# A transformer layer on one core: another order of TensorE's work in the attention units, in the lead and at the end

## The edit

1. `ORDER`: the values carried over from the unit before stand one by one between loads, and pieces are spread otherwise. ScalarE's copy of the second sum (`take_sums(u - 1, 1)`) comes after the exponentials of slot 1 instead of slot 0. Unit 0, which has no values carried over, gets an order of its own.
2. Lead: the value projection of the second half of sequence 1 goes to banks 6 and 7 and no longer waits for the key copy; the last `EARLY` entry comes after all pieces; GpSimd does the first `split_top` ahead of the second half of `scale(3)` and of the `ramp` memsets.
3. End: the last step's down matmuls go to two banks, two tiles to each, and the add and the store are done in two halves, the stores from SyncE and ScalarE.

```diff
--- before.py
+++ after.py
@@ -73,9 +73,12 @@
 
 
 
-ORDER = "SPSPSSVVaVSSPPSSVSSSPVSSPSSPSSVSPSPSSVSPSVSPSSPVSSbSPSPSVSPSSVSSPSPSVSS"
+ORDER = "SPSSVSSVaPSSSPVSPSSVPSSSVSSPSPSSVSPVSSPSVPSbSSPSPSSVSSPSPSVSPSSVPSSSPVS"
 LATE = 3
 NB = 4
+
+
+FIRST_ORDER = "PSSPSSaSSPSPSVSSSPVSSPSSPSSVSPSPSSVSPSVSPSSPVSSbSPSPSVSPSSVSSPSPSVSS"
 
 
 
@@ -86,7 +89,9 @@
     out = []
     last = u == UNITS - 1
     seen = {"S": 0, "V": 0, "P": 0, "Q": 0}
-    for letter in LAST_ORDER if last else ORDER:
+    if not u:
+        seen["V"] = LATE
+    for letter in LAST_ORDER if last else ORDER if u else FIRST_ORDER:
         n = seen.get(letter, 0)
         seen[letter] = n + 1
         if letter == "S":
@@ -94,7 +99,7 @@
         elif letter == "V":
             if n >= LATE:
                 out.append(("values", u, n - LATE))
-            elif u:
+            else:
                 out.append(("values", u - 1, len(SLOTS) - LATE + n))
         elif letter == "a":
             out.append(("turn", u, 1))
@@ -128,7 +133,8 @@
     if n == NC0 + 2:
         LEAD.append(("turn", 0, 0))
     done, due = (AHEAD + -(-(len(EARLY) - AHEAD) * k // NP) for k in (n, n + 1))
-    LEAD += EARLY[done:due]
+    LEAD += EARLY[done:min(due, len(EARLY) - 1)]
+LEAD.append(EARLY[-1])
 ORDERS = [unit_order(u) for u in range(UNITS)]
 USES = [e for e in LEAD + [e for o in ORDERS for e in o] if e[0] in ("piece", "turn")]
 USE = {e: r for r, e in enumerate(USES)}
@@ -243,6 +249,8 @@
         BANK_V = 3
         BANKS_PROJ, BANK_TURN, BANK_GATE, BANK_UP, BANK_DOWN = (5, 6), 7, (0, 1), (2, 4), 3
 
+        LAST_DOWN = BANKS_PROJ[0]
+
         BANK_RANK, FIRST_RANK = BANK_GATE[0], BANK_UP[1]
 
         def wide(banks):
@@ -251,7 +259,7 @@
             return at.rearrange("p z (j c) -> p z j c", c=WIDE)
 
         def v_banks(b, h):
-            return (6, 7) if (b, h) in ((0, 1), (1, 0)) else (2, 3)
+            return (6, 7) if (b, h) in ((0, 1), (1, 0), (1, 1)) else (2, 3)
 
         def pair_banks(r):
             return slice(4 + 2 * (r % 2), 6 + 2 * (r % 2))
@@ -381,6 +389,12 @@
 
 
         FRONT = {"tanh": 25, "rank": 39, "turn": 39}
+
+        def store_last(eng, z):
+            eng.wait_ge(y_set, STEPS + z)
+            first = TILES - TPH + 2 * z
+            eng.dma_start(out_tiles[:, first:first + 2, :], y[:, 1, 2 * z:2 * z + 2, :]).then_inc(y_out[1], 16)
+
         block = ctx.enter_context(nc.Block())
 
         @block.sync
@@ -558,10 +572,12 @@
                     sp.wait_ge(inv_out, 16 * BATCH)
                 reload(n)
                 store(*divmod(n - 4, 2))
-            for n in range(STEPS - 2, STEPS + 1):
+            for n in range(STEPS - 2, STEPS):
                 store(*divmod(n - 1, 2))
+
+            store_last(sp, 0)
             for h in range(2):
-                sp.wait_ge(y_out[h], 16 * BATCH)
+                sp.wait_ge(y_out[h], 16 * (BATCH + h))
 
         @block.gpsimd
         def _(pool):
@@ -605,9 +621,9 @@
             load_first(g, 0, 1)
             rsqrt1(4, 2)
 
-            def scale(b):
+            def scale(b, halves=range(2)):
                 pool.wait_ge(rstd_set, b + 2)
-                for h in range(2):
+                for h in halves:
                     pool.wait_ge(turned[h], b)
                     for i in range(TPH):
                         n = 2 * b + h
@@ -628,7 +644,7 @@
 
             scale(2)
             rsqrt1(6, 2)
-            scale(3)
+            scale(3, range(1))
 
             def split_top(u, c):
                 pool.wait_ge(top_set, 2 * u + c + 1)
@@ -643,10 +659,8 @@
                 g.tensor_tensor(parts[:, :, 2, :, :], rest_of, parts[:, :, 1, :, :],
                                 ALU.subtract).then_inc(top_part_set, 1)
 
-            for e in range(EXPERTS):
-                last = g.memset(ramp[:, :, e:e + 1], float(EXPERTS - e))
-            last.then_inc(const_set, 2)
             split_top(0, 0)
+            scale(3, range(1, 2))
 
             def add_bo(i):
                 for j in range(TPH):
@@ -656,6 +670,9 @@
             take_rest(1, 0)
             take_parts(1, 0)
             split_top(0, 1)
+            for e in range(EXPERTS):
+                last = g.memset(ramp[:, :, e:e + 1], float(EXPERTS - e))
+            last.then_inc(const_set, 2)
             pool.wait_ge(bias_set, 1)
 
             def spare(u):
@@ -832,7 +849,7 @@
                                  ps[:, load_at(u, n) % 3, 0:heads * cols].rearrange("p (s t) -> p s t", s=heads),
                                  ACT.Exp, scale=SCALE).then_inc(exp_done, 1)
                     if n == SLOT_LOADS[i][-1]:
-                        if i == 0 and u:
+                        if i == 1 and u:
                             take_sums(u - 1, 1)
                         if i == LAST[0] + 2:
                             take_sums(u, 0)
@@ -882,6 +899,7 @@
                 if more:
                     copy_rank(n + 1, 1 - h)
                     copy_xs(n + 1, 1 - h)
+            store_last(act, 1)
 
         @block.vector
         def _(dve):
@@ -1114,7 +1132,14 @@
                 back(n4, 3)
                 if n + 2 <= STEPS:
                     residual(n + 2, b + 1, h)
-                finish(n, b, h)
+                if n < STEPS:
+                    finish(n, b, h)
+            for z in range(2):
+                dve.wait_ge(down_mm, STEPS + z)
+                hold(dve, y_out[h], b * 16)
+                tiles = slice(2 * z, 2 * z + 2)
+                v.tensor_tensor(y[:, h, tiles, :], ps[:, (BANK_DOWN, LAST_DOWN)[z], 2 * P * z:2 * P * (z + 1)]
+                                .rearrange("p (n f) -> p n f", n=2), x1_of(b, h)[:, tiles, :], ALU.add).then_inc(y_set, 1)
 
         @block.tensor
         def _(pe):
@@ -1140,7 +1165,7 @@
 
             def project_v(b, h):
                 pe.wait_ge(xn_t_set[h], b + 1)
-                if (b, h) != (1, 0):
+                if b != 1:
 
                     pe.wait_ge(qk_set[h], 2 * b + 2)
                 at = wide(v_banks(b, h))
@@ -1288,6 +1313,9 @@
                 last.then_inc(values_mm, 1)
 
             for e in LEAD:
+                if e == ("piece", 0, 1):
+
+                    pe.wait_ge(v_set[1], 2)
                 if e[0] in ("piece", "turn"):
                     use(e)
                 else:
@@ -1344,6 +1372,20 @@
                                   skip_group_check=True)
                 if prs[-1] == PAIRS - 1:
                     last.then_inc(down_mm, 1)
+
+            def last_down(n, n4):
+
+                hold(pe, y_set, n - 1)
+                for prs, tiles in (((0, 1), range(TPH)), ((2, 3), range(2)), ((2, 3), range(2, TPH))):
+                    pe.wait_ge(hidden_set, n4 + prs[-1] + 1)
+                    for pr in prs:
+                        for i in tiles:
+                            bank = BANK_DOWN if i < 2 else LAST_DOWN
+                            last = mm(ps[:, bank, i * P:(i + 1) * P], hidden[:, pr, i * P:(i + 1) * P],
+                                      w_d[:, pr, :], start=(pr == 0 and i % 2 == 0), stop=(pr == PAIRS - 1),
+                                      skip_group_check=True)
+                    if prs[-1] == PAIRS - 1:
+                        last.then_inc(down_mm, 1)
 
             def project_tile(n):
                 if n == 0:
@@ -1385,10 +1427,12 @@
                     project3(n + 2, h)
                 if n == 1:
                     pe.wait_ge(sum_set, 2 * UNITS)
+                if not more:
+                    last_down(n, n4)
+                    continue
                 down(n, n4, (0, 1))
-                if more:
-                    spread_rank(n + 1, 1 - h)
-                    turn_xs(n + 1, 1 - h)
+                spread_rank(n + 1, 1 - h)
+                turn_xs(n + 1, 1 - h)
                 down(n, n4, (2, 3))
```

## What the kernel has to compute

```python
def layer(x):
    h = layernorm(x)
    q, k, v = h @ Wq.T + bq, h @ Wk.T + bk, h @ Wv.T + bv       # split in 16 heads of 8
    scores = einsum("bhqd,bhkd->bhqk", q, k) / sqrt(8)
    attn = softmax(where(causal, scores, NEG))
    x = x + einsum("bhqk,bhkd->bhqd", attn, v) @ Wo.T + bo
    h = layernorm(x)
    logits = h @ gate_w.T
    sel, rw = argmax(logits), sigmoid(max(logits))
    out = 0
    for e in range(8):
        xs = h * (rw * (sel == e))
        out += (xs @ w_up[e].T) * silu(xs @ w_gate[e].T) @ w_down[e].T
    return x + out
```

## Baseline

| | before |
|---|---|
| measured, median of three | 518.72 us |
| profiled execution, its own time | 516.74 us |
| its span | 515.0 us |
| TensorE busy | 491.0 us (95%) |
| VectorE busy | 442.9 us (86%) |
| ScalarE busy | 375.8 us (73%) |
| GpSimd busy | 226.6 us (44%) |
| chain that ended last | PE 62%, DVE 28%, POOL 4%, ACT 3% |

### Profiler output for the unedited kernel

One profiled execution on the slowest core, in us unless ns is written; L12 is line 12 of the kernel. 1 busy time (PEld: TensorE's weight loads), 2 busy tenths in 40 slices (PEclk: granted clock), 3 DMA queues, 4 the chain that ended last, 5 costly groups with the idle time before them and its releaser, 6 DMA issues.

```text
span 515.0 us, 12759 instructions
## 1 busy us (share of the span) xinstructions
PE 491.0 (95%) x4785; PEld 216.7 (42%) x4785; DVE 442.9 (86%) x696; ACT 375.8 (73%) x788; POOL 226.6 (44%) x531
## 2 busy tenths in 40 slices
PE   7788899999999999999999999999999999999997
PEld 6654324333332433333243333324333247777764
DVE  6897799999999999999999999999998358888864
ACT  7534598888989888898988889898888972223321
POOL 6596266353444635345363534546253242222200
PEclk9999799999999999999999999999999999999999
DMA  6341112322203231220323202021130312222001
GB/s 177 88 129 45 33 55 84 101 60 79 75 12 92 76 100 58 31 74 12 93 75 100 59 20 75 15 78 41 39 99 4 87 30 68 62 63 61 22 22 41
DMA packets 33774, 32.63 MB, mean 63 GB/s; under 512 B 10672, under 2 KB 27184, under 8 KB 33712
## 3 DMA queue, kind: packets, MB, share of 16 engines
q1 hardware_dynamic: 33472, 31.41, 21.9%
q0 software_dynamic: 192, 0.26, 0.2%
q10 hardware_dynamic: 48, 0.13, 0.1%
HBM read 20.26 MB, written 11.01 MB: 61 GB/s over the span
## 4 chain that ended last, share of the span: by engine, by line
PE 62%; DVE 28%; POOL 4%; ACT 3%; issue 2%; DMA 1%; ACTq 0%; POOLq 0%; DVEq 0%
PE ps L1286 19%; PE ps L1270 10%; DVE top_p L983 10%; PE ps L1231 8%; DVE top_p L978 7%; DVE top_p L980 6%; PE ps L1342 6%; PE ps L1328 5%; PE ps L1333 5%; POOL xn L614 2%; ACT sum_sb L822 2%; DVE top L999 2%; PE ps L1239 2%; PE ps L1304 1%; PE ps L1225 1%
## 5 line engine op out<-in xcount | busy, mean ns | idle before, releaser
L831 ACT ACTIVATE prob<-ps 128x512 f32<-128x512 f32 (+2 forms) x640 | 303.5, 565 | 34.5 <-PE ps L1270 33.2
L699 POOL TENSOR_SCALAR_AFFINE_SELECT prob<-prob 128x256 f32<-128x256 f32 x256 | 99.4, 415 | 177.6 <-ACT prob L831 174.3
L1270 PE MATMUL ps<-q_rows,k_rows 51*128 51x512 bf16 (+3 forms) x768 | 170.4, 330 | 0.9 <-ACT gate_x L777 0.7
L978 DVE TENSOR_REDUCE top_p<-ps 128x2 f32<-128x1024 f32 x128 | 150.9, 1220 | 10.6 <-PE ps L1231 9.6
L1286 PE MATMUL ps<-prob,v_all 128*9 128x512 f32 (+3 forms) x1536 | 158.0, 491 | 1.4 <-POOL prob L699 0.2
L1231 PE MATMUL ps<-k_rows,q_rows 48*128 48x128 bf16 (+3 forms) x1024 | 114.0, 266 | 6.7 <-DVE top_p L983 4.1
L1270 PEld LDWEIGHTS ps<-q_rows,k_rows 51*128 51x128 bf16 x768 | 53.5, 94 | 145.9 <-ACT prob L831 128.7
L983 DVE TENSOR_REDUCE top_p<-ps 128x8 f32<-128x1024 f32 x64 | 76.7, 1219 | 11.1 <-PE ps L1239 10.7
L980 DVE TENSOR_REDUCE top_p<-ps 128x4 f32<-128x1024 f32 x64 | 75.2, 1214 | 2.5 <-PE ps L1231 2.4
L1231 PEld LDWEIGHTS ps<-k_rows,q_rows 48*128 48x128 bf16 x1024 | 45.5, 94 | 25.4 <-DVE top_p L983 8.3
L1286 PEld LDWEIGHTS ps<-prob,v_all 128*9 128x9 f32 x1536 | 24.5, 88 | 51.7 <-issue 31.1
(11 more groups left out here) (118 smaller groups left out, 445.7 us busy)
## 6 DMA issues: line engine op xcount, KB each, us to landing
split_parts<-part SPq DMA_DIRECT2D x12, 384.0 KB, 4.1
k_rows<-split_parts SPq DMA_DIRECT2D x31, 96.0 KB
q_rows<-split_parts SPq DMA_DIRECT2D x30, 96.0 KB
value_sums<-sum_sb SPq DMA_DIRECT2D x128, 18.0 KB
x_sb<-x SPq DMA_DIRECT2D x8, 256.0 KB, 4.5
q_rows<-split_parts SPq DMA_DIRECT2D x32, 64.0 KB
k_rows<-split_parts SPq DMA_DIRECT2D x32, 64.0 KB
qk<-value_sums SPq DMA_DIRECT2D x8, 256.0 KB, 3.6
```

The lines of the kernel that those rows point to most:

```text
L699: last = g.affine_select(out=quarter, in_=quarter, pattern=[[0, GH], [1, Q]], base=Q * (1 - z), channel_multiplier=-1, compare_op=ALU.is_g ...
L831: a.activation(prob[:, i % NB, g0:g0 + heads, 0:cols], ps[:, load_at(u, n) % 3, 0:heads * cols].rearrange("p (s t) -> p s t", s=heads), AC ...
L978: return v.tensor_reduce(top_p[:, c, place, s:s + 3:2, m], banks, AX.X, ALU.max)
L1270: last = mm(ps[:, l % 3, m * cols:(m + 1) * cols], k_rows[rows, k, j // TPH, s + m, j % TPH * P:(j % TPH + 1) * P], q_rows[rows, k, c, s + ...
```

## Measured

The kernel now needs 1.0% less time.

The kernel after took 512.58 us, the median of ten executions (510.23 to 514.07), where the kernel before took 518.68 us beside it (514.84 to 518.92). The ratio is 0.9898, with a 95% interval of 0.9878 to 0.9918: about 1% faster. The forecast was 513.0 us.

What follows compares the result with a forecast made beforehand. It took TensorE (24.16 of 25 us) and VectorE (23.59) as nearly full in the units, and VectorE as binding the lead. Terms 3.5 + 1.6 + 0.3 + 0.35 = 5.8 us off 518.72 gave 513.0 us, range 507.5 to 517.5.

Steps and rivals of the forecast that it cites:

- The lead: Before the units: GpSimd's split ahead of half the scaling ends TensorE's 1.88 us wait, 1.6 us; earlier value projection, 0.3 us.
- The units: In 14 units: the new order gives back some 0.25 us of VectorE's 1.2 us starving in each, 3.5 us in all.
- The forecast's other half: In the units: TensorE waits for maxima after two adjacent pieces; the new order has none adjacent; no separate size given.
- The reason given for the gain in the units: In each unit: one value fewer in the longest stretch without a piece, no two pieces adjacent; some 0.25 us.
- ScalarE does not bind: In the units: ScalarE, busy 22.31 of 25 us, follows without binding; its later second-sum copy still comes in time.
- The end: At the kernel's end: the last add of 0.69 us becomes two halves, the first under the matmuls; about 0.35 us.
- The way to the other side: In 14 units: TensorE waits 0.4 us more for exponentials in each, undoing the gains; about 520 us; no chance of its own.

## Review

### Why the prediction was right, and in which terms it was not

The forecast was 513.0 us and faster by over 1%; 512.58 us was measured, against 518.68, a ratio of 0.9898 (0.9878 to 0.9918). The main cause of the gain is that VectorE, and what hangs on it, gets its work earlier at three places, in two traces whose spans are 515.0 and 510.6 us: 2.0 us in the lead, where TensorE no longer waits 1.9 us for GpSimd, 1.8 us over the units, and 0.6 us at the end. That is 4.4 us of the 6.1 us between the medians. The rest goes with TensorE's clock (last point).

Two words are used below. A piece is one tile of scores that TensorE delivers and of which VectorE takes the row maxima; a value is four matmuls on the exponentials that ScalarE has made.

**The lead: forecast 1.6 us and a few tenths, traced 2.0 us; right.** TensorE had waited 1.9 us for the maxima of unit 0 that GpSimd splits into three parts, because GpSimd was scaling eight tiles first (33.46 to 39.68 us on the chain that ended last). The forecast gave this wait 1.6 us and the other changes of the lead 0.3. With GpSimd's program alone changed, so that the split goes ahead of the last four tiles, the wait went and VectorE's second copy of turned maxima came 1.31 us earlier; with all three lead changes it came 2.0 us earlier. So the split was worth 1.3 us and not 1.6, and the others 0.7 us and not 0.3: the two errors cancel. The 0.7 us belong to the bank change, the later last value projection and unit 0's order together, which were not run apart. With the split alone VectorE still waited 0.81 us for the piece behind the last value projection, a wait that is gone with all three.

**The units: forecast 0.25 us a unit and 3.5 us in all, traced 0.15 us a unit and 1.8 us; this term was twice too large.** The forecast had VectorE starve while TensorE has no piece for it, and the order give a fifth of that back. The starving is what the runs show, at the place that was named: in the front of the unit one wait of 0.65 us became two of 0.28 and 0.16. The copy of turned maxima came every 22.49 us before and every 22.34 us after. VectorE's idle time in a unit fell from 1.18 to 0.99 us. Four orders of the 71 letters (the front is the first 20 to 22 of them) have these idle times:

| order of the unit | period | VectorE idle | remainder |
|---|---|---|---|
| before | 22.49 us | 1.18 us | 21.31 us |
| after | 22.34 us | 0.99 us | 21.35 us |
| new front, old rest | 22.85 us | 1.45 us | 21.40 us |
| old front, new rest | 23.37 us | 2.11 us | 21.26 us |

The remainder is VectorE's own work with its short gaps, 21.26 to 21.40 us a unit. Each of the idle times has TensorE as its releaser. The table is an account and not yet a cause: the remainders spread by 0.14 us, as much as the 0.15 us that the change gained, though little beside the 1.0 us by which the four periods differ. The size was wrong since the forecast took a share of the 1.2 us by judgement, and no row supported it.

Why TensorE delivers earlier is argued only. The forecast's other half, that TensorE would stop waiting for maxima at two pieces side by side, did not come: over the 295 us from 85 us on TensorE waited 6.6 us for VectorE before and 8.5 us after. What fell is TensorE's busy time for the same work, from 21.94 to 21.60 us a unit. One unit each of the four orders of the table, in its order (length, then busy times of PE, PEld, DVE, ACT, POOL, granted clock, DMA share):

```profile
104.65:127.14 22.49, 21.94 (x254) 7.72 (x254) 21.08 (x24) 19.81 (x42) 10.87 (x27) 1.00 0.27 80
```

```profile
102.42:124.75 22.33, 21.60 (x258) 7.19 (x254) 21.16 (x23) 19.95 (x43) 11.05 (x27) 1.00 0.29 80
```

```profile
219.12:241.97 22.85, 22.18 (x258) 7.39 (x254) 21.17 (x24) 19.80 (x43) 10.95 (x27) 1.00 0.15 44
```

```profile
223.10:246.47 23.37, 21.80 (x252) 7.07 (x252) 21.09 (x25) 20.22 (x43) 10.96 (x26) 1.00 0.15 43
```

The ends of matmuls are modelled in the profile, so a short wait can hide in this busy time. The last two periods differ from the middle ones. One gained 0.51 us (23.29 to 22.78), and the last, which ends in the last unit, whose order is unchanged, gave 0.66 us back (22.18 to 22.84).

**The reason given for the gain in the units was too narrow.** The forecast credited the front of the unit, its first twenty or so letters: values carried over stand apart, one fewer of them in the longest stretch without a piece. With the new front alone in the old order the kernel took 522.25 us, 0.9% more than the kernel before. With the rest of the new order behind the old front it took 529.66 us, 2.4% more. Only the two together gained. The first of these kernels moved ScalarE's copy of the carried sum one slot later, as the whole change does; the second left it where it was, so its loss is not the order's alone for certain. All the same the places of the letters can't be judged by themselves: the same front went with a gain of 0.15 us a unit in one order and with a loss of 0.36 in the other. Why is not shown. A count of pieces in the stretch from the one turn to the other did not sort the orders either (7 before, 8 after, 6 and 9 in the two slower ones, the largest count with the most starving). What rule would give the best order stays open.

**ScalarE does not bind: not refuted, and not shown.** In the units it was busy 22.31 of 25 us before and 22.61 after, and TensorE's matmuls show no wait for it in either kernel. It had idled 10.1 us in 13 units ahead of the copy of the carried sum. With the copy put one slot later that idle time was gone, also with the front alone, where the kernel was slower. Moving the last value of the first sum a load earlier in the kernel before, or a load later in the kernel after, left the periods at 22.49 and 22.34 us, so the copy of the first sum does not set the pace. The carried sum's copy was not moved alone.

There is a rival for the gain in the units that no run tested. TensorE's weight loads (PEld), which the profile shows apart from the matmuls, did idle up to the end of an exponential, and less so after the change. From 85 to 380 us (total us, times, longest us), before and then after:

```profile
PEld ps L1270 <- ACT prob L831: 104.8, 196, 0.9
```

```profile
PEld ps L1295 <- ACT prob L848: 70.8, 145, 0.9
```

That is 8.1 us a unit before and 5.4 after. Matmuls were running through most of it, and then it may cost nothing; whether all of it does, the traces don't tell. Against it as the cause stands that it does not sort the orders: in the two slower ones it was 92.2 us (new front alone) and 74.6 us (new rest alone). So some of the 0.34 us by which TensorE's busy time fell can be time that it spent behind ScalarE.

**The end: forecast 0.35 us, traced 0.6 us.** The last add went from 0.69 to 0.42 us; from the last matmul's end to the end of the span it is 2.75 us after and 3.4 us before. The forecast left out that what follows the add, the last store, became shorter too: 2.3 us in place of 2.7 from the last add's end to the end of the span, with half the bytes in it. The end was not run by itself.

**The way to the other side, that TensorE would wait for exponentials, did not come.** TensorE's matmuls in the units after waited for VectorE's maxima (8.5 us in 13 units) and not for ScalarE. They did wait for exponentials with the new rest behind the old front: 8.5 us in 26 waits, 0.65 us a unit. So this way was a real one, in another order.

**The median fell by 6.1 us, the traced spans by 4.4 us; that the forecast met the median within 0.4 us is luck.** The terms of the forecast sum to 5.8 us, and in the traces they are 4.4 us; the units' term alone was 1.7 us too large. What lies between is TensorE's clock, as far as the executions show. In eight of the nine executions profiled its granted clock was 0.50, the 1.2 GHz level, for 3 to 8 us somewhere between 30 and 66 us, and the place and the number of these stretches changed between executions. With the lead's changes alone there was none, with the loop's changes alone two (41 to 45 and 58 to 66 us). The same program ran at both levels twice. A stretch from 55 to 62 us cost 2.3 us, and one from 30 to 38 us cost 3.4 us (the second copy of turned maxima at 59.07 us in place of 55.67).

The mean granted clock of every execution sorts the times. With two such stretches it was 0.990 or less in the profiled executions, with one 0.992 to 0.994, with none 1.00:

| mean granted clock | kernel before, three later series | kernel after |
|---|---|---|
| 0.989 to 0.990 | 518.9 us (median of 9) | none |
| 0.992 to 0.993 | 517.5 us (23) | 512.9 us (7) |
| 0.997 | 516.0 us (7) | 511.6 us (2) |
| 1.00 | none | 510.2 us (1) |

At the same clock the change is worth 4.4 to 4.6 us, which is what the traces say. The executions of the kernel before that gave 518.68 us are on record without their clocks. Six of those ten took 518.65 to 518.92 us, where the executions at 0.989 to 0.990 lie, so most of them had a second low stretch as far as their times tell, and that makes the other 1.5 us or so. That is hardly chance: of 66 executions with the old lead none had a clock of 1.00 and 22 had 0.990 or less, and of 19 with the new lead seven had 1.00 and none 0.990 or less. In the new lead TensorE is busier (11.22 of the 12 us from 40 us on, and 10.47 before). That this is why the clock stays up is argued, not shown.

"TensorE: Matmul & The Clock Gate" of the Trainium skill says, in Part 1, that a gate sets the array's clock by how busy the engine has recently been, with 1.2 and 2.4 GHz as its two states. Both levels are in the traces here. How busy the engine was does not by itself sort the executions. Up to 55 us the kernel after and the one with the lead's changes alone run the same program, and TensorE was as busy in both (1.34 and 1.38 us from 52 to 54 us, 0.66 us from 54 to 55); behind that the clock fell in the first and not in the second.

### What to carry to other kernels

Where two engines are both above 90% busy in a loop, measure the period of one event in the trace, and for each of the two subtract its idle time. The larger remainder is an estimate of what the period can fall to. Here VectorE's is 21.3 us of 22.5 but TensorE's 21.9, which leaves some 0.6 us a unit of waiting, and not the 1.2 us that VectorE's idle time suggests. It is an estimate only, since TensorE's busy time changed with the order, from 21.6 to 22.2 us. Don't credit one part of a reordering with the gain: its halves alone cost 0.9% and 2.4%, together they saved 0.5%. A small operation that a bottleneck waits for goes ahead of bulk work on a helper engine, if that bulk is needed later: moving four short instructions, with eight memsets out of their way, brought VectorE's next work forward by 1.3 us. And compare executions at the same granted clock before a difference of medians is given to the program: here 6.1 us became about 4.5.

### What the runs showed of the hardware that was not expected

The stretches at half the granted clock moved between executions: 56 to 64 us before, 55 to 62 after, 42 to 46 and 59 to 66 in the kernel before with one value moved a load earlier, only 30 to 38 in the kernel after with one value moved a load later, none with the lead's changes alone. In the window of that low stretch from 30 us on (length, busy times of PE, PEld, DVE, ACT, POOL, granted clock, DMA share) TensorE was busy 10.82 of 12 us:

```profile
28.00:40.00 12.00, 10.82 (x90) 6.15 (x90) 8.41 (x20) 3.56 (x11) 8.55 (x13) 0.72 0.45 128
```

The executions of one kernel spread by up to 4 us (514.84 to 518.92 before), as large as the difference that the change makes in the traces, and one such stretch cost 2.3 or 3.4 us. The period of a unit, in contrast, is the same to 0.03 us in every middle unit of a trace, and tells 0.15 us apart with one profile.

One of VectorE's reductions to row maxima reads 1,024 elements of each partition from PSUM and takes 1.21 to 1.23 us, 17 times a unit. By the table of "VectorE: DVE Perf Modes" of the Trainium skill, in the section on the TRN2 errata, it would be an estimated 1.19 us (120 + 1,024 cycles at 0.96 GHz). The trace agrees to 3%.
